# Half 0 of the tokens goes through chunks 0 and 1 ahead of half 1, with smaller first loads

### What is the reference?

```python
x = x + L0(x, cond)          # mixture of gated MLPs
x = x + L1(x, cond)          # base linear layer + LoRA, mixed by cond
x = x + L2(x, cond)          # masked linear layer, weights mixed by cond
x = x + L3(x, cond)          # the same again

def _gemma_mlp(x, gate_w, up_w, down_w):
    g = einsum('bsh,hi->bsi', x, gate_w)
    u = einsum('bsh,hi->bsi', x, up_w)
    return einsum('bsi,ih->bsh', gelu(g, approximate=True) * u, down_w)

def L0(x, router_logits):    # 8 experts, the top 2 of each batch row, and a shared one
    rw = softmax(router_logits)
    w, sel = top_k(rw, 2)
    w = w / w.sum(-1)
    out = sum over the two selected e of w_e * _gemma_mlp(x, gate[e], up[e], down[e])
    return out + _gemma_mlp(x, shared_gate, shared_up, shared_down)
```

### What does the change do?

The first transfer of gate and up is cut in two, gate first, and the first x block in two of 256 tokens (`FIRST`); chunk 1's weights are issued ahead of the x blocks of half 1; the router's input follows all of ScalarE's x loads. VectorE casts the first x block's high part, in two pieces. TensorE's order was (chunk 0, half 0), (0, 1), (1, 0), (1, 1) and is (0, 0), (1, 0), (0, 1), (1, 1); within (0, 1) up now comes ahead of gate, and the gates of (0, 1) and of chunk 1 swap their banks. The steps of ScalarE and VectorE are reordered to match, GpSimd's sums for chunk 3 wait for the hidden values of (0, 1), and 7 warm-up matmuls replace 10. The new semaphores' declarations are left out.

```diff
@@ -32,7 +32,10 @@
 JOBS = 1 + TOP_K
 CHUNKS = JOBS * CPE
 ALL = BATCHES * CHUNKS
-WARM_UP = 10
+WARM_UP = 7
+
+
+FIRST = 256
 
 
 PLAIN = 2
...
@@ -296,12 +304,14 @@
                     sp.wait_ge(mix_done, BATCHES * (q - GS + 1))
                 sp.dma_start(g[:, q % GS, :], mix[:, q, :]).then_inc(g_in[q % GS], 16)
 
-            load_gate_up(0, SHARED)
-            load_x0(1, 0)
+            sp.dma_start(gu_raw[:, 0, G0:G1 + 1, :].rearrange("p k n -> p (k n)"), w_gate_up[SHARED, 0][:, 2 * P:]
+                         ).then_inc(gate0_in, 16)
+            sp.dma_start(gu_raw[:, 0, U0:U1 + 1, :].rearrange("p k n -> p (k n)"), w_gate_up[SHARED, 0][:, 0:2 * P]
+                         ).then_inc(gu_in[0], 16)
+            load_gate_up(1, SHARED)
             load_x0(1, 1)
             for k in range(KT):
                 sp.wait_ge(x0_in[k][1], 16)
-            load_gate_up(1, SHARED)
             load_down(0, SHARED)
             load_gate_up(2, SHARED)
 
...
@@ -361,6 +371,8 @@
                     pool.wait_ge(gu_in[s], 16 * (c // WS + 1))
                 else:
                     pool.wait_ge(matrix_placed, 1)
+                if c == PLAIN + 1:
+                    pool.wait_ge(hl_done[1], 1)
                 if c >= PLAIN + 2:
                     pool.wait_ge(hl_done[1], max(PLAIN, c - PLAIN - 1))
                 step(pool.tensor_tensor(gu_raw[:, s, E1:E3 + 1, :], gu_raw[:, s, U1:G0 + 1, :],
...
@@ -404,14 +416,10 @@
 
             def gate_up_high(c):
                 s = c % WS
-                if c >= PLAIN:
-                    act.wait_ge(gusum_done, fast(c))
-                    if c >= WS:
-                        act.wait_ge(up0_done, c - WS + 1)
-                    act.copy(gu_high[:, s, 1:8, :], gu_raw[:, s, 1:8, :]).then_inc(guh_done, 1)
-                else:
-                    act.wait_ge(gu_in[s], 16)
-                    act.copy(gu_high[:, s, 0:4, :], gu_raw[:, s, 0:4, :]).then_inc(guh_done, 1)
+                act.wait_ge(gusum_done, fast(c))
+                if c >= WS:
+                    act.wait_ge(up0_done, c - WS + 1)
+                act.copy(gu_high[:, s, 1:8, :], gu_raw[:, s, 1:8, :]).then_inc(guh_done, 1)
 
             def down_high(c):
                 act.wait_ge(dn_in[c % DS], 16 * (c // DS + 1))
...
@@ -423,7 +431,8 @@
                 act.wait_ge(gate_done[t], c + 1)
                 if c:
                     act.wait_ge(hid_done[t], c)
-                act.activation(gelu[:, t, :], (bank_x, bank_z)[t][:], ACT.Gelu_apprx_tanh).then_inc(gelu_done[t], 1)
+                gate = (bank_x, bank_z)[t if c >= PLAIN else c]
+                act.activation(gelu[:, t, :], gate[:], ACT.Gelu_apprx_tanh).then_inc(gelu_done[t], 1)
 
             def hidden_high(c, t):
                 act.wait_ge(hid_done[t], c + 1)
...
@@ -519,35 +528,38 @@
             def evict(out, place, bias):
                 act.activation(out, place, ACT.Identity, bias=bias).then_inc(final_out, 1)
 
-            act.dma_start(xblock(0, 0, 0), xT[0, 0, :, 0, :]).then_inc(x0_in[0][0], 16)
+            act.dma_start(xblock(0, 0, 0)[:, :FIRST], xT[0, 0, :, 0, :FIRST]).then_inc(x00_in, 16)
+            act.dma_start(xblock(0, 0, 0)[:, FIRST:], xT[0, 0, :, 0, FIRST:]).then_inc(x0_in[0][0], 16)
+            act.dma_start(xblock(0, 1, 0), xT[0, 0, :, 1, :]).then_inc(x0_in[1][0], 16)
             act.dma_start(xblock(0, 0, 1), xT[0, 1, :, 0, :]).then_inc(x0_in[0][1], 16)
             act.dma_start(logits[:].rearrange("p b e -> p (b e)"),
                           cond.rearrange("b e -> (b e)").unsqueeze(0).to_broadcast([P, BATCHES * EXPERTS])
                           ).then_inc(cond_in, 16)
             act.wait_ge(zeros_done, 1)
             act.activation(table_scratch[:], zeros[:, 0:1], ACT.Exp)
-            split_x0(R1, 0, 0)
+            act.wait_ge(xbh_done, 1)
             split_x0(R2, 1, 0)
+            act.wait_ge(guh_done, 1)
+            act.wait_ge(gu_in[1], 16)
+            act.copy(gu_high[:, 1, 0:4, :], gu_raw[:, 1, 0:4, :]).then_inc(guh_done, 1)
             split_x0(X01, 0, 1)
             split_x0(R3, 1, 1)
             act.wait_ge(neg_done, 1)
             for b in range(BATCHES):
                 act.activation(prob[:, b, :], top[:, b, :], ACT.Exp, bias=neg_max[:, b:b + 1]).then_inc(exp_done, 1)
             gelu_step(0, 0)
-            act.wait_ge(guh_done, 1)
-            gate_up_high(1)
             split_sum(0, 0)
+            gelu_step(1, 0)
             hidden_high(0, 0)
             down_high(0)
+            split_sum(0, 1)
             gelu_step(0, 1)
-            split_sum(0, 1)
+            hidden_high(1, 0)
+            split_sum(0, 2)
             hidden_high(0, 1)
             gate_up_high(2)
-            split_sum(0, 2)
-            gelu_step(1, 0)
             gelu_step(1, 1)
             down_high(1)
-            hidden_high(1, 0)
             hidden_high(1, 1)
 
             for c in range(PLAIN, ALL):
...
@@ -832,37 +844,52 @@
                 dve.tensor_scalar(pick_safe[:], pick[:], float(EXPERTS - 1), None, ALU.min).then_inc(pick_done, 1)
 
             dve.memset(zeros[:], 0.0).then_inc(zeros_done, 1)
-            dve.wait_ge(gu_in[0], 16)
-            dve.tensor_copy(gu_high[:, 0, 0:4, :], gu_raw[:, 0, 0:4, :]).then_inc(guh_done, 1)
-            gate_up_low(0)
+            def first_high(block, landed, done):
+                dve.wait_ge(landed, 16)
+                dve.tensor_copy(gu_high[:, 0, block:block + 2, :], gu_raw[:, 0, block:block + 2, :]).then_inc(done, 1)
+
+            def first_low(block, high_done, done):
+                dve.wait_ge(high_done, 1)
+                dve.tensor_tensor(gu_low[:, 0, block:block + 2, :], gu_raw[:, 0, block:block + 2, :],
+                                  gu_high[:, 0, block:block + 2, :].bitcast(F32), ALU.subtract).then_inc(done, 1)
+
+            first_high(G0, gate0_in, gate0h_done)
+            dve.wait_ge(x00_in, 16)
+            dve.tensor_copy(xb_high[0][:, R1, :FIRST], xblock(0, 0, 0)[:, :FIRST]).then_inc(x00h_done, 1)
+            first_low(G0, gate0h_done, gate0l_done)
+            dve.wait_ge(x0_in[0][0], 16)
+            dve.tensor_copy(xb_high[0][:, R1, FIRST:], xblock(0, 0, 0)[:, FIRST:]).then_inc(xbh_done, 1)
+            first_high(U0, gu_in[0], guh_done)
+            first_low(U0, guh_done, gul_done)
+            dve.wait_ge(x00h_done, 1)
             split_x(0, R1, xblock(0, 0, 0))
             split_x(0, R2, xblock(0, 1, 0))
+            gate_up_low(1)
+            split_x(0, X01, xblock(0, 0, 1))
             dve.wait_ge(cond_in, 16)
             for b in range(BATCHES):
                 dve.max(top[:, b, :], logits[:, b, :]).then_inc(top_done, 1)
             dve.wait_ge(top_done, BATCHES)
             dve.tensor_scalar(neg_max[:], top[:, :, 0], -1.0, None, ALU.mult).then_inc(neg_done, 1)
-            split_x(0, X01, xblock(0, 0, 1))
             split_x(0, R3, xblock(0, 1, 1))
             x_sum(0, 0)
+            x_sum(0, 1)
             hidden_step(0, 0)
-            gate_up_low(1)
-            x_sum(0, 1)
+            split_sum(0, 0)
             hidden_low(0, 0)
             down_low(0)
-            split_sum(0, 0)
+            hidden_step(1, 0)
+            x_sum(0, 2)
             hidden_step(0, 1)
-            x_sum(0, 2)
+            hidden_low(1, 0)
             hidden_low(0, 1)
+            gate_up_low(2)
+            hidden_step(1, 1)
             split_sum(0, 1)
-            gate_up_low(2)
-            hidden_step(1, 0)
-            hidden_step(1, 1)
             x_sum(0, 3)
-            split_sum(0, 2)
             hidden_low(1, 1)
             down_low(1)
-            hidden_low(1, 0)
+            split_sum(0, 2)
             split_sum(0, 3)
 
             for c in range(PLAIN, ALL):
...
@@ -949,40 +976,55 @@
                 pe.wait_ge(gul_done, c + 1)
 
             def first_half():
+                def one_pass(out, weights, block, v, place, columns=slice(0, TN), start=False, stop=False):
+                    return pe.matmul(out[:, columns], weights[:, 0, block, :], v[:, place, columns], start=start, stop=stop,
+                                     skip_group_check=True)
+
+                gate, up = bank_x, bank_y[0]
+                high, low = xb_high[0], xb_low[0]
+                pe.wait_ge(gate0h_done, 1)
+                pe.wait_ge(x00h_done, 1)
+                one_pass(gate, gu_high, G0, high, R1, slice(0, FIRST), start=True)
+                pe.wait_ge(xbh_done, 1)
+                one_pass(gate, gu_high, G0, high, R1, slice(FIRST, TN))
+                pe.wait_ge(gate0l_done, 1)
+                one_pass(gate, gu_low, G0, high, R1)
                 pe.wait_ge(guh_done, 1)
-                for n, place in enumerate((R1, R2)):
-                    pe.wait_ge(xbh_done, n + 1)
-                    for out, block in ((bank_x, (G0, G1)[n]), (bank_y[0], (U0, U1)[n])):
-                        pe.matmul(out[:], gu_high[:, 0, block, :], xb_high[0][:, place, :], start=n == 0, stop=False,
```

(75 more changed lines are left out.)

### What did one profiled run look like?

The page is one execution under the profiler, slowest core; times in us unless marked ns, Lnnn a source line. Parts: engine busy times, 40 slices in busy tenths (PEclk is TensorE's granted clock), DMA queues, the critical chain, the costliest instruction groups (busy, mean ns, idle before and its releaser), DMA issues.

```text
span 387.6 us, 5888 instructions
## 1 busy us (share of the span) xinstructions
PE 383.9 (99%) x1707; PEld 316.0 (82%) x1707; DVE 325.7 (84%) x523; ACT 263.3 (68%) x479; POOL 83.2 (21%) x152
## 2 busy tenths in 40 slices
PE   8999999999999999999999999999999999999997
PEld 4888888888888888888888888888888888888885
DVE  4988898899899888888978888998898877899874
ACT  6777567767767666675677667566766666777745
POOL 0446112211311321221131113112211122211000
PEclk9999999999999999999999999999999999999999
DMA  5662212312312232231221112221211111200014
GB/s 195 222 222 55 70 41 75 101 44 68 97 54 68 67 111 68 74 105 42 68 82 42 41 41 87 93 68 57 67 41 43 41 46 51 68 16 14 14 48 171
DMA packets 19856, 28.84 MB, mean 74 GB/s; under 512 B 2672, under 2 KB 9456, under 8 KB 19824
## 3 DMA queue, kind: packets, MB, share of 16 engines
q1 hardware_dynamic: 19248, 27.73, 22.8%
q10 hardware_dynamic: 576, 0.73, 0.5%
HBM read 26.36 MB, written 2.10 MB: 73 GB/s over the span
## 4 chain that ended last, share of the span: by engine, by line
PE 99%; DVE 0%; issue 0%
PE gate L938 12%; PE gate L940 12%; PE gate L939 12%; PE acc L938 11%; PE acc L940 11%; PE acc L939 11%; PE up_even L938 5%; PE up_even L940 5%; PE up_even L939 5%; PE up_odd L938 5%; PE up_odd L940 5%; PE up_odd L939 5%; PE up_odd L1056 1%; PE gate L956 0%; PE up_even L956 0%; PE up_even L966 0%
## 5 line engine op out<-in xcount | busy, mean ns | idle before, releaser
L426 ACT ACTIVATE gelu<-gate 128x512 f32<-128x512 f32 x96 | 58.1, 606 | 50.5 <-PE gate L940 50.4
L366 POOL TENSOR_TENSOR gu_raw<-gu_raw 128x256 f32<-128x256 f32 x47 | 35.0, 745 | 261.1 <-DVE h_low L675 243.5
L938 PE MATMUL gate<-xb_high,gu_high 128*128 128x512 f32 x194 | 75.5, 389 | 0.0
L940 PE MATMUL gate<-xb_low,gu_high 128*128 128x512 f32 x194 | 75.5, 389 | 0.0
L939 PE MATMUL gate<-xb_high,gu_low 128*128 128x512 f32 x194 | 75.5, 389 | 0.0
L938 PE MATMUL acc<-h_high,dn_high 128*128 128x512 f32 x192 | 74.8, 390 | 0.0
L939 PE MATMUL acc<-h_high,dn_low 128*128 128x512 f32 x192 | 74.8, 389 | 0.0
L940 PE MATMUL acc<-h_low,dn_high 128*128 128x512 f32 x192 | 74.7, 389 | 0.0
L681 DVE TENSOR_TENSOR gate<-gate,t 128x512 f32<-128x512 f32 x47 | 32.9, 699 | 32.5 <-ACT p L462 32.5
L646 DVE TENSOR_TENSOR gu_low<-gu_raw,gu_high 128x896 fp32r<-128x896 f32 (+1 forms) x49 | 53.4, 1091 | 0.2
L411 ACT CAST gu_high<-gu_raw 128x896 fp32r<-128x896 f32 x47 | 45.2, 961 | 0.0
(11 more groups left out here) (170 smaller groups left out, 669.0 us busy)
## 6 DMA issues: line engine op xcount, KB each, us to landing
gu_raw<-w_gate_up SPq DMA_DIRECT2D x48, 256.0 KB, 2.7
dn_raw<-w_down SPq DMA_DIRECT2D x48, 128.0 KB, 2.0
g<-mix SPq DMA_DIRECT2D x16, 256.0 KB, 3.0
x<-xT SPq DMA_DIRECT2D x2, 512.0 KB, 5.5
outT<-y SPq DMA_DIRECT2D x4, 256.0 KB, 2.0
x<-xT ACTq DMA_DIRECT2D x2, 256.0 KB, 4.3
x<-xT SPq DMA_DIRECT2D x2, 256.0 KB, 4.6
m<-masks SPq DMA_DIRECT2D x1, 512.0 KB
```

Of the source, the lines that this page charges most:

```text
L366: step(pool.tensor_tensor(gu_raw[:, s, E1:E3 + 1, :], gu_raw[:, s, U1:G0 + 1, :], gu_raw[:, s, U0:U0 + 1, :].to_broadcast([P, 2, P]), ALU. ...
L426: act.activation(gelu[:, t, :], (bank_x, bank_z)[t][:], ACT.Gelu_apprx_tanh).then_inc(gelu_done[t], 1)
L938: pe.matmul(out, w_high, v_high, start=start, stop=False, skip_group_check=True)
L940: return pe.matmul(out, w_high, v_low, start=False, stop=stop, skip_group_check=True)
```

### What were the times without the change?

| | |
|---|---|
| time, median of 3 runs | 389.31 us (389.31 to 389.34) |
| the profiled execution's own time | 389.44 us |
| its span | 387.6 us |
| PE busy | 383.9 us (99%), 1707 matmuls |
| DVE busy | 325.7 us (84%) |
| ACT busy | 263.3 us (68%) |
| POOL busy | 83.2 us (21%) |
| HBM | 73 GB/s over the span |
| granted TensorE clock | 1.00 |
| landing of gate and up (256 KB), median | 2.7 us |
| landing of down (128 KB), median | 2.0 us |

### What happened to the run time?

Slower: a run takes 0.59% more time than it did.

The time went from 389.34 us (median of 13 runs, 389.23 to 389.88) to 392.09 us (median of 13 runs, 390.16 to 393.88). The ratio over all runs is 1.0059, with a 95% interval of 1.0040 to 1.0077 (the two medians alone give 1.0071). 388.3 us was forecast. The runs also spread over 3.7 us where they had spread over 0.65 us: four of the 13 took 390.2 to 390.4 us and the other nine 392.0 to 393.9 us, and none lies between.

A forecast was written before the change was run, and what follows sets the result against it. TensorE was taken to bound the kernel from first matmul to last. An earlier end of the first half gained 1.2 us, gaps took 0.2, so 389.3 - 1.0 = 388.3 us, range 387.7 to 389.4.

The forecast's parts named there:

- TensorE bounds the kernel; only the start can shift, or gaps open behind it.: Whole kernel: TensorE is 99% of the chain; its work stays, except one matmul split in two.
- The first real matmul starts near 4.0 us, 1.5 us earlier.: Kernel start: first loads land near 3.2 us, seven warm-ups end near 3.95, so real matmuls start 1.5 us earlier than 5.50.
- The second x block lands about where it did, so its passes run from about 5.9.: First half of chunk 0: the second x block's landing hardly moves, so TensorE's passes on it run from about 5.9 us.
- the forecast's own list: VectorE's casts and low parts from 3.2 us, about 0.25, 0.25, 0.4, 0.5, 0.4, 0.65, 0.65 and 0.7, ending near 7.0.
- End of this half at 7.4 in place of 8.63: 1.2 us gained.: First twelve matmuls, chunk 0, half 0: they end at 7.4 us, where they took until 8.63, gaining 1.2 us.
- 0.2 us for gaps, since chunk 2's low parts hang on half 1.: Chunk 2's start: low parts, before 0.77 us ahead of their matmul, now hang on half 1's later hidden values; 0.2 us lost.
- the 1.0 us: Whole kernel: the net gain forecast after taking off 0.2 us for gaps, from 389.3 to 388.3 us.
- Strongest way to the other side: a short, often waiting start keeps TensorE slow for some ten matmuls, 2 us, near 390.2.: Rival at the start: 0.43 us pace for some ten matmuls more, 2 us, ending near 390.2 us; slower had 0.14.

The follow-up runs named there:

- another kernel with the block as far ahead: Router's input issued ahead of half 1's x block and VectorE's maxima ahead of chunk 1's low part, against the kernel with the second x block ahead: 390.85 us.

### Why was the prediction wrong?

**The main cause.** The kernel became slower because the second x block of half 0, without which the very first product can't be ended, lands later: in the profiled execution its cast starts at 8.07 us in place of 5.53, TensorE stands idle for 2.2 us, and the granted clock is at the 1.2 GHz level from 9.0 to 12.4 us behind it. The block is now the third transfer on ScalarE's queue, with chunk 1's 256 KB of weights beside it on the other; before, it was the second on SyncE's. With that block alone put ahead of chunk 1's weights, in halves on both queues, its cast started at 5.77 us, the idle time was gone, and the kernel took 390.55 us in place of 392.09. The block's last share landed at 7.99 in place of 5.50 us: 1.0 us of these 2.5 us is already in the fifteenth share (6.50 us), and 1.5 us is that of the one share that came last. The place of the block accounts for the first part at most: in another kernel with the block as far ahead, three shares were again 1.2 us late and the cast started at 7.67 us. The Trainium skill, page "DMA: Bandwidth & Descriptors", section "Issuing engines are not separate DMA queues", says that transfers issued from ScalarE and SyncE run on the same 16 DMA engines and interleave. The trace agrees: from 5.0 to 6.5 us, with transfers of both queues under way, the engines are 100% busy at 364 GB/s, so what is issued on one queue delays the other.

The second cause is the new order of work: the first gelu starts 1.8 us later (10.9 in place of 9.1 us) even where no block is late, as VectorE takes the router's maxima (at 8.62 in place of 6.82 us) and ScalarE the exponentials (9.10 in place of 7.29 us) behind the splits of chunk 1's weights; the router's input had long landed, at 6.84 us (all as measured in the kernel told next). With the old first loads and ten warm-ups, and the order of work new (chunk 1's weights still ahead of the last x block, the first x block still cast in two pieces), the kernel took 390.42 us, 0.9 us above the kernel before. In its trace half of the extra time stands ahead of chunk 1, at VectorE's low part of the first x block, and half at the first down product; with the block ahead and gelu's table loaded from the start (that kernel leaves the router's softmax weights out), the gap at that product fell from 0.78 to 0.10 us.

**"TensorE bounds the kernel; only the start can shift, or gaps open behind it."** Right: in the profiled execution the whole difference lies ahead of 13 us, and behind it the matmuls follow one another as before.

**"The first real matmul starts near 4.0 us, 1.5 us earlier."** Right: 3.97 us. But only 0.87 us of that lead was left at the sixth pass (6.14 for 7.01 us). The fifth and sixth need the low part of the first x block, which VectorE ended at 5.75 us. The first passes also started up to 0.43 us apart until 5.7 us, the pace of the warm-ups, but that cost next to nothing: in three kernels with small first loads whose second to fourth pass were already 0.23 us apart, the sixth started at 6.05, 6.10 and 6.12 us.

**"The second x block lands about where it did, so its passes run from about 5.9."** This is the step that failed. The passes ran from 8.74 us. I took the landing over from the kernel before although the diff moves the block to another queue and puts other transfers in front of and beside it. The larger part of the delay, one of 16 shares landing 1.5 us after the others, could not be read from the trace before, where all shares of that block land within 0.6 us; but I left no room for it either. The 5.9 does not follow from the forecast's own list either: that has the first x block's low part end at 5.65 us, and two passes on it come ahead of the second block's, so 6.1 us.

**"End of this half at 7.4 in place of 8.63: 1.2 us gained."** Wrong by what hung on that landing: chunk 1 started at 11.32 us. With the block put ahead it started at 8.27, where it waited for the low part of chunk 1's weights, and in the best execution (one table load less) at 7.85, so even with a prompt block the forecast was some 0.5 us too early.

**"0.2 us for gaps, since chunk 2's low parts hang on half 1."** Right in itself, and too small as the sum's only term for gaps. In the changed kernel no gap shows there, as TensorE was late itself. With the block put ahead the gap at chunk 2 is there and costs 0.2 us: the low part ends at 19.51 us and the matmul starts at 19.61, 0.35 us after the one before. But 1.2 us in all were lost behind the start of chunk 1, of which 0.86 at the first down product of chunk 0 (0.78 ahead of it and 0.08 at the next step), which the forecast put at nothing: the first gelu had moved from 9.10 to 10.94 us. Even with prompt loads the change would thus not have brought the 1.0 us.

**"Strongest way to the other side: a short, often waiting start keeps TensorE slow for some ten matmuls, 2 us, near 390.2."** The size was near and the mechanism another: nine matmuls were slow, at a cost of 1.7 us, but behind the idle time, not as a longer warm-up, and the slow pace ahead of it cost less than 0.1 us. (388.3 + 2 is also 390.3 and not 390.2.) With ten warm-ups in place of seven the kernel still took 391.16 us; with matmuls on zeros filling the wait the slow stretch was gone and chunk 1 started 1.67 us earlier, 0.64 us of it because the block landed earlier in that execution. A share of the warm-up in the fall of the clock is not excluded: none of the ten runs with ten warm-ups had a mean granted clock below 0.999, five of the 13 with seven had. The Trainium skill, "TensorE: Matmul & The Clock Gate", section "What's actually happening", says that the throttled state is the default and that activity releases the throttle. The trace agrees: the granted clock is 0.51 behind the idle stretch, and 1.00 again once matmuls had followed one another from 8.74 to 12.4 us. I gave a slower time 14% and the range ended at 389.4: too little for a start whose transfers were cut and reordered.

**Open.** Why single shares of the transfers straggle. As one share of every load behind the first ones is late by the same 1.5 us, one of the 16 DMA engines that fell behind once would explain it; that is argued and not shown. In the four traces with the small first loads, in which the block was late, one to three shares land 1.0 to 1.5 us after the rest, in another two with small loads none does, and with the old loads (before, and with only the order changed) none does. The timed runs point the same way: with the old first loads they spread over 0.5 to 0.8 us, with the small ones over 1.2 to 3.7 us. The traces don't tell what holds those shares up, nor whether it is the small size or the number of transfers under way. That the runs of the change at 392.0 us and above had such stragglers and the four near 390.3 us had none is only argued.

### What carries over to other kernels?

When loads are reordered to start an engine sooner, write down for each of the first consumers what now stands in front of its operand and beside it on all queues, and how far its last share may lag; the engine that starts sooner only reaches the next missing operand sooner. A wait of 2 us near the start can cost nearly twice its length (here 2.4 and 1.7 us), since the clock may fall behind it, in some executions and not in others. And look at what the other engines do one step later: a table load and the router's small steps, which had been off the path, were on it once the order of the halves was turned.

### What did the runs show of the hardware?

The granted clock fell from 2.4 to 1.2 GHz behind 2.2 us of idle TensorE in the profiled execution of the changed kernel (0.51 from 9.0 to 12.4 us), but not behind 1.95 us in the one with ten warm-ups, nor behind 1.40 us in the one with the router's input ahead. In 8 of the 13 runs of the change the mean granted clock is 0.999 or 1.000, so the same kernel has executions with the fall and without; how long TensorE stood idle in those is not traced.

The time at which the pace of the first matmuls rose also differed: the tenth warm-up of one execution ended near 4.6 us (ten in 3.63 us), while ten in the kernel before took 4.45 us at 0.43 us each. The first clock event of the trace, full clock, stands at 3.6 us in the one and at 5.5 us in the other, and at 5.5 us in the changed kernel. Ahead of its first event the profile prints a granted clock of 1.00 as well, so there the pace of the matmuls tells more than that column.

```profile
0.94 3.63 PE L1098 MATMUL up_odd<-zeros 128*128 128x512 bf16 x10 [0.94 <-DVE zeros L846]
```

A transfer of 256 KB over 16 shares is only as early as its last share: with 15 of 16 there, the operand of the whole product was missing for another 1.5 us, at 34 GB/s in all from 7 to 8 us.
